# Loads of tokens, keys, values and weight pieces issued from ScalarE's queue instead of SyncE's in an attention and mixture-of-experts layer

**Profile.** The page is one execution under the profiler, slowest core; times in us unless marked ns, Lnnn a source line. Parts: engine busy times, 40 slices in busy tenths (PEclk is TensorE's granted clock), DMA queues, the critical chain, the costliest instruction groups (busy, mean ns, idle before and its releaser), DMA issues.

```text
span 1487.3 us, 24376 instructions
## 1 busy us (share of the span) xinstructions
PE 1423.2 (96%) x8624; PEld 1261.2 (85%) x8624; DVE 1031.4 (69%) x1682; ACT 774.3 (52%) x2029; POOL 189.0 (13%) x200
## 2 busy tenths in 40 slices
PE   7999988999999999999999999999999799999995
PEld 6888877999889899989899998989998578898884
DVE  4422237777787777787877778787777768776767
ACT  4212216555565655565655556555555534777770
POOL 0000000000000000000000000000004313777760
PEclk9999999999999999999999999999999999999998
DMA  7576545334453443364433445353332500987619
GB/s 257 160 234 170 138 160 178 121 122 135 147 180 123 144 137 120 123 182 159 136 118 121 143 142 176 121 168 117 121 122 72 184 30 20 313 289 256 191 43 339
DMA packets 189622, 230.98 MB, mean 155 GB/s; under 512 B 22675, under 2 KB 123063, under 8 KB 185418
## 3 DMA queue, kind: packets, MB, share of 16 engines
q1 hardware_dynamic: 179530, 212.77, 45.3%
q0 software_dynamic: 9984, 16.82, 3.5%
HBM read 161.85 MB, written 83.36 MB: 165 GB/s over the span
## 4 chain that ended last, share of the span: by engine, by line
PE 61%; DVE 8%; DMA 5%; issue 5%; ACT 4%; POOL 3%; SPq 0%; ACTq 0%; POOLq 0%; DVEq 0%
PE ps_q L84 7%; PE ps_y L85 7%; PE ps_y L86 7%; PE ps_y L84 7%; PE ps_q L86 7%; PE ps_q L85 7%; PE ps_s L1077 5%; PE ps_o L84 2%; DMA slots_y<-y_out,slot_row 2%; PE ps_s L1079 2%; PE ps_o L86 2%; PE ps_o L85 2%; PE bank L84 2%; POOL slots_y L1693 2%; PE bank L86 2%
## 5 line engine op out<-in xcount | busy, mean ns | idle before, releaser
L84 PE MATMUL ps_q<-xt,wq_hi 128*128 128x256 f32 x1024 | 297.6, 291 | 4.4 <-PEq L119 4.4
L85 PE MATMUL ps_q<-xt,wq_lo 128*128 128x256 f32 x1024 | 290.6, 284 | 0.0
L86 PE MATMUL ps_q<-xt,wq_hi 128*128 128x256 f32 x1024 | 290.2, 283 | 0.0
L894 ACT ACTIVATE s_sb<-s_sb,nmax 128x128 f32<-128x128 f32 x512 | 200.0, 393 | 134.4 <-DVE nmax L983 134.3
L880 ACT ACTIVATE s_cross<-ps_s 128x512 f32<-128x512 f32 x128 | 76.4, 597 | 263.2 <-PE ps_s L1079 263.2
L85 PE MATMUL ps_y<-wo_hi,o_lo 128*128 128x512 f32 x512 | 204.0, 398 | 0.0
L86 PE MATMUL ps_y<-wo_lo,o_hi 128*128 128x512 f32 x512 | 203.6, 398 | 0.0
L84 PE MATMUL ps_y<-wo_hi,o_hi 128*128 128x512 f32 x512 | 203.2, 397 | 0.0
L84 PEld LDWEIGHTS ps_q<-xt,wq_hi 128*128 128x128 f32 x1024 | 196.8, 192 | 5.0 <-issue 4.8
L85 PEld LDWEIGHTS ps_q<-xt,wq_lo 128*128 128x128 f32 x1024 | 197.1, 192 | 0.0
L86 PEld LDWEIGHTS ps_q<-xt,wq_hi 128*128 128x128 f32 x1024 | 196.8, 192 | 0.0
(11 more groups left out here) (261 smaller groups left out, 3149.4 us busy)
## 6 DMA issues: line engine op xcount, KB each, us to landing
xt<-x_scratch SPq DMA_DIRECT2D x32, 1024.0 KB, 5.5
p_table<-p_blocks SPq DMA_DIRECT2D x128, 256.0 KB, 2.0
p_lo<-p_table SPq DMA_DIRECT2D x512, 64.0 KB, 2.2
w_raw<-in_L_ffn_ew SPq DMA_DIRECT2D x93, 256.0 KB, 3.8
v_full<-v_out SPq DMA_DIRECT2D x64, 128.0 KB, 2.6
k_full<-k_out SPq DMA_DIRECT2D x16, 512.0 KB, 2.8
w_raw<-in_L_xattn_Wq SPq DMA_DIRECT2D x16, 512.0 KB, 5.7
kt_raw<-k_full SPq DMA_DIRECT2D x32, 256.0 KB, 2.8
```

The source lines that it names most:

```text
L84: pe.matmul(out, w_hi, x_hi, start=first, stop=False)
L85: pe.matmul(out, w_lo, x_hi, start=False, stop=False)
L86: return pe.matmul(out, w_hi, x_lo, start=False, stop=last)
L894: last = act.activation(s_sb[:, i], s_sb[:, i], ACT.Exp, bias=nmax[:, i:i + 1], accum_out=sums[:, i:i + 1])
```

**Old kernel.**

| | us |
|---|---|
| median of 3 runs | 1489.2 (1489.16 to 1489.25) |
| profiled execution: its own time | 1489.02 |
| its span, first to last instruction | 1487.3 |
| TensorE busy (matmul) | 1423.2 (96%) |
| VectorE busy | 1031.4 (69%) |
| ScalarE busy | 774.3 (52%) |

**Computes.**

```python
def _L0_xattn_ref(latents, context, Wq, Wk, Wv, Wo):
    ...
    hidden_states = jnp.concatenate([context, latents], axis=1)
    q = (latents @ Wq).reshape(b, q_len, N_KV_HEADS, N_GROUPS, HEAD_DIM)
    k = (hidden_states @ Wk).reshape(b, kv_len, N_KV_HEADS, HEAD_DIM)
    v = (hidden_states @ Wv).reshape(b, kv_len, N_KV_HEADS, HEAD_DIM)
    scores = jnp.einsum('bqhgd,bkhd->bhgqk', q, k) * scale
    attn = jax.nn.softmax(scores.astype(jnp.float32), axis=-1).astype(q.dtype)
    out = jnp.einsum('bhgqk,bkhd->bqhgd', attn, v)
    return out @ Wo

x = x + jnp.tanh(g_xattn[0]) * _L0_xattn_ref(_layernorm(x, axis=-1), ctx_4096, ...)
x = x + jnp.tanh(g_ffn[0]) * _L0_ffn_ref(_layernorm(x, axis=-1), ...)
```

**Patch.** The functions that load pieces, tokens, keys and values take the engine as an argument. After the first loads, which stay on SyncE, they are issued by ScalarE in each step, between its copy of the cross scores (s_cross) and its copy of the returned probabilities (p_hi), with the same waits before them. SyncE is left with the store and the four loads of the probabilities. Some loads stand one step later than before: tokens of the odd quad at j = 4 instead of 3, pieces 6 and 7 at j = 4 instead of 3, keys at 2 and 6, values at 3 and 7, pieces 2 to 5 at j = 2 to 5.

```diff
+        def load_piece(eng, g, i):
+            if not (first(g) and i < 2):
+                eng.wait_ge(w_lo_made, PIECES * g + i - 1)
+            src = wq_v[g, :, :, 256 * i:256 * i + 256] if i < 4 else wo_v[g, :, 2 * i - 8:2 * i - 6, :]
+            eng.dma_start(piece_raw(i), src).then_inc(raw_in[i % 2], 16)
...
         def sync(sp):
...
-            def octet(t, o, g):
-                fetches = not at_end(t)
-                for j in range(8):
-                    m, q = 8 * t + j, 2 * t + j // 4
-                    after = (2 * o + j // 4 + 2) % 8
-                    more = q + 2 < QUADS * NKV
-                    if j == 0:
-                        sp.wait_ge(queries, 4 * q + 4)
-                        if more:
-                            load_xt(after, 0)
-                        if fetches and o == 3:
-                            load_piece(g, 0)
-                            load_piece(g, 1)
-                    if m >= 1:
-                        load_p(m - 1)
-                    store_p(m)
-                    common["sync_extra"](sp, m)
-                    if j == 3 and q + 3 < QUADS * NKV:
-                        sp.wait_ge(queries, 4 * q + 8)
-                        load_xt((after + 1) % 8, 1)
-                    if j % 4 == 1 and more:
-                        sp.wait_ge(k_lo_made, q + 2)
-                        load_kt(g, after)
-                    if j % 4 == 2 and more:
-                        sp.wait_ge(v_lo_made, q + 2)
-                        load_vt(g, after)
-                    if t == 0 and j < 2:
-                        load_piece(0, 6 + j)
-                    if fetches and o == 3 and 1 <= j <= 4:
-                        load_piece(g, j + 1)
-                    if fetches and o == 0 and j == 3:
-                        load_piece(g, 6)
-                        load_piece(g, 7)
-            for t in range(4 * NKV):
-                octet(t, t % 4, (t + 1) // 4)
+            for m in range(STEPS):
+                if m >= 1:
+                    load_p(m - 1)
+                store_p(m)
+                common["sync_extra"](sp, m)
             load_p(STEPS - 1)
...
+            def loads(act, t, j, o, g):
+                q = 2 * t + j // 4
+                after = (2 * o + j // 4 + 2) % 8
+                fetches = not at_end(t)
+                if j == 0 and q + 2 < QUADS * NKV:
+                    act.wait_ge(queries, 4 * q + 4)
+                    load_xt(act, after, 0)
+                if j == 4 and q + 2 < QUADS * NKV:
+                    act.wait_ge(queries, 4 * q + 4)
+                    load_xt(act, after, 1)
+                if j % 4 == 2 and q + 2 < QUADS * NKV:
+                    act.wait_ge(k_lo_made, q + 2)
+                    load_kt(act, g_of(q + 2), after)
+                if j % 4 == 3 and q + 2 < QUADS * NKV:
+                    act.wait_ge(v_lo_made, q + 2)
+                    load_vt(act, g_of(q + 2), after)
+                if t == 0 and j in (1, 2):
+                    load_piece(act, 0, 5 + j)
+                if fetches and o == 3:
+                    if j == 0:
+                        load_piece(act, g, 0)
+                        load_piece(act, g, 1)
+                    if 2 <= j <= 5:
+                        load_piece(act, g, j)
+                if fetches and o == 0 and j == 4:
+                    load_piece(act, g, 6)
+                    load_piece(act, g, 7)
...
             def step(s, o, g):
...
                     act.activation(s_cross[:], ps_s[:, :, 1], ACT.Copy).then_inc(cross_copied, 1)
+                    loads(act, s.t, j, o, g)
                 if s.pv:
                     act.wait_ge(p_in[j % 2], 64 * (4 * s.t + j // 2))
```

More of the change, by code:

```diff
@@ L750, in stage_two, with load_xt, load_kt, load_vt @@
                              "o_lo_made": o_lo_made}
-        def sync(sp):
[L753 to L767, removed]
+        def load_piece(eng, g, i):
[3 more added lines that the diff above has]
+            eng.dma_start(piece_raw(i), src).then_inc(raw_in[i % 2], 16)
+        def load_xt(eng, quad_in_head, parity):
+            eng.dma_start(f32(xt[parity][:]), scratch["x"][quad_in_head]).then_inc(xt_in[parity], 16)
+        def load_kt(eng, g, quad_in_head):
+            eng.dma_start(kt_raw[:].rearrange("p b k -> p (b k)"), scratch["k_full"][g, quad_in_head]).then_inc(kt_in, 16)
+        def load_vt(eng, g, quad_in_head):
+            eng.dma_start(vt_raw[:], scratch["v_full"][g, quad_in_head]).then_inc(vt_in, 16)
+        def sync(sp):
             def store_p(m):
@@ L783, in sync @@
             for i in range(2, 6):
-                load_piece(0, i)
+                load_piece(sp, 0, i)
                 if i == 3:
-                    load_kt(0, 0)
-                    load_xt(1, 1)
-                    load_vt(0, 0)
+                    load_kt(sp, 0, 0)
+                    load_xt(sp, 1, 1)
+                    load_vt(sp, 0, 0)
                 if i == 5:
                     sp.wait_ge(k_lo_made, 1)
-                    load_kt(0, 1)
+                    load_kt(sp, 0, 1)
@@ L793, in sync @@
                     sp.wait_ge(v_lo_made, 1)
-                    load_vt(0, 1)
-            def octet(t, o, g):
-                fetches = not at_end(t)
-                for j in range(8):
-                    m, q = 8 * t + j, 2 * t + j // 4
-                    after = (2 * o + j // 4 + 2) % 8
-                    more = q + 2 < QUADS * NKV
-                    if j == 0:
-                        sp.wait_ge(queries, 4 * q + 4)
-                        if more:
-                            load_xt(after, 0)
-                        if fetches and o == 3:
-                            load_piece(g, 0)
-                            load_piece(g, 1)
-                    if m >= 1:
-                        load_p(m - 1)
-                    store_p(m)
-                    common["sync_extra"](sp, m)
-                    if j == 3 and q + 3 < QUADS * NKV:
-                        sp.wait_ge(queries, 4 * q + 8)
-                        load_xt((after + 1) % 8, 1)
-                    if j % 4 == 1 and more:
-                        sp.wait_ge(k_lo_made, q + 2)
-                        load_kt(g, after)
-                    if j % 4 == 2 and more:
-                        sp.wait_ge(v_lo_made, q + 2)
-                        load_vt(g, after)
-                    if t == 0 and j < 2:
-                        load_piece(0, 6 + j)
-                    if fetches and o == 3 and 1 <= j <= 4:
-                        load_piece(g, j + 1)
-                    if fetches and o == 0 and j == 3:
-                        load_piece(g, 6)
-                        load_piece(g, 7)
@@ L834, in sync @@
-            for t in range(4 * NKV):
-                octet(t, t % 4, (t + 1) // 4)
+                    load_vt(sp, 0, 1)
+            for m in range(STEPS):
[3 more added lines that the diff above has]
+                common["sync_extra"](sp, m)
             load_p(STEPS - 1)
@@ L871, in values_hi, with g_of @@
                 act.activation(vt[quad_parity][:, :, 0], vt_raw[:], ACT.Copy).then_inc(v_hi_made, 1)
+            def loads(act, t, j, o, g):
[25 more added lines that the diff above has]
+                    load_piece(act, g, 7)
+            def g_of(quad):
+                return quad // QUADS
             def step(s, o, g):
```

**Estimate beforehand.** TensorE was taken to bound the attention, idling only in 8.3 us of waits for p_lo. The sum was 1489.2 - 1.4 + 4.8 + 1.0 = 1493.6 us, range 1485.5 to 1501.

**Outcome.** New time over old: 1.0057, so slower.

The changed kernel takes 1496.4 us (median), the kernel before 1489.2 us: slower by a ratio of 1.0057, 95% interval 1.0038 to 1.0076. The profiled execution of the changed kernel took 1494.68 us, its span 1492.9 us; the span of the one before was 1487.3 us.

A forecast was written before the change was run, and what follows sets the result against it.

The forecast's parts named there:

- the tokens start 1.6 us later at each change of key head: At three changes of key head: tokens move behind s_cross, the last Wo piece lands 1.6 us later, 4.8 us lost.
- the 1.4 us of waits outside the changes of key head are won: Elsewhere in attention: returning probabilities no longer queue behind tokens and pieces on SyncE, 1.4 us won.
- three issues in a row on ScalarE delay p_hi: At three steps j = 0 of o = 3: issues overrun p_hi's 0.93 us free by some 0.3 each, 1 us lost.
- the way to the other side: Two queues land pieces before ScalarE wants them; all 8.3 us of waits go, about 1481 us; faster by over 0.2%: 0.18.

**Why the prediction was right in direction, and where its steps missed.**

Right: TensorE bounds the attention stage, and the change makes it pay through its waits for the low part of the probabilities (p_lo). Between 270 and 1120 us of the profiled executions they grew from 8.3 to 12.0 us. The forecast was 1493.6 us, slower by 4.4; measured were 1496.4 us, slower by 7.2, within the range. That the total came so near is in part luck: two terms of the sum were too large, by 2.3 and 1.0 us, and stood in for one of the wrong sign, by 2.6 us, and for one that was left out, 1.7 us.

Main cause: transfers that someone is about to wait for land later, because a megabyte of tokens now leaves 1.0 us later than before: right ahead of the weight pieces in ScalarE's queue, and beside the probabilities in SyncE's. Where the key head changes, the last piece of Wo stands behind the tokens; its split by ScalarE and VectorE then holds up the next step's scores and with them TensorE. With the last two pieces of Wo merely put ahead of the tokens in that queue the kernel took 1488.2 us, a ratio of 0.9994 to the kernel before instead of 1.0057: the whole loss is gone on balance. With the tokens issued 3.66 us ahead of the copy of the cross scores, still by ScalarE, it took 1485.7 us, 0.9967. Both edits put the changes of key head better than they were before, by 2.7 and 4.1 us in one trace of each; the first leaves the other part of the loss, in the octets (8 steps each) that fetch Wq, where it is.

That other part, 2.0 us in the changed kernel's trace, is the lateness of the tokens: with these alone put back on SyncE it falls to 0.5. In the six kernels traced whose tokens leave there with the copy of the cross scores, the octets that fetch Wq are 1.3 to 2.8 us longer than before, and in the four whose tokens leave earlier there, 0.5 us at most. At one step of such an octet the probabilities' last load took 8.13 us instead of 7.20. A return to the old order at the three changes of key head alone left a ratio of 1.0026, with 0.2 us more at the key heads and 2.3 us more in these octets.

Step by step:

- Forecast: the tokens start 1.6 us later at each change of key head, and the last piece lands as much later, 4.8 us in all. The mechanism was right, the sizes off. The tokens were only 1.0 us later against the copy of the cross scores, since they leave with the start of that copy and not with its end (490.63 and 490.62 us). TensorE's waits there grew by 2.5 us (6.9 to 9.4) and not 4.8: the last piece was split 1.46 and 1.62 us later at two changes, and 0.55 us earlier at the one where SyncE's issue of the tokens alone had taken 2.15 us before.
- What the sum left out: time at the lower clock. After the longest wait, 3.4 us, the granted clock was 0.72 over the next 6 us, which is 1.7 us of work at full speed. The changed kernel has two such losses in the stage, the kernel before one. From step 6 of the stage to step 110 the changed kernel's trace is 6.3 us longer: 3.7 us of waits, 1.7 us of clock, 0.9 us not accounted for. In eight of the nine other kernels traced, waits and clock added up in the same way give the change of this stretch to within 0.6 us, in the ninth to within 1.4. Why the medians moved by somewhat more, 7.2 us, is not shown.
- Forecast: the 1.4 us of waits outside the changes of key head are won, because the probabilities no longer queue behind tokens and pieces. This step failed: those waits grew to 2.6 us. A queue of its own gave the probabilities no share of the transfer engines of its own; their load of 8.13 us had no token or piece ahead of it in its queue, but tokens and two pieces beside it in the other.
- Forecast: three issues in a row on ScalarE delay p_hi (ScalarE's copy of the high part of the probabilities) at three steps, 1 us lost. The delay came, 0.98 us at such a step (0.50 us behind the copy of the cross scores before, 1.48 after), just over the 0.93 us that were free. It is not seen in the time: with all issues moved behind that copy, which starts again after 0.50 us, the ratio was 1.0058.
- Forecast as the way to the other side: two queues move the bytes faster than one. It did not happen: the last Wo piece was split later at two of the three changes.

What stays open: why the last piece is late at the changes of key head even when the tokens are in time. Tokens put back on SyncE, alone, left 1.0042 and 3.0 us more at the key heads; in the kernel before, late tokens alone cost 0.2% (1.0021 held back on SyncE at the key heads, 1.0020 issued by ScalarE everywhere). The probabilities that now run beside the last piece are the suspect, but holding them until that piece is issued gave 1.0083 with the tokens late and 1.0018 with the tokens in time, with 6.5 and 2.8 us more at the key heads, so they are not shown to be it. Put behind the piece in one queue they were tried only together with the tokens' old place, and there the key heads lost 0.2 us.

**What to carry to other kernels.**

Before a load is moved to another engine's queue, look at what it will stand ahead of there, and at what the old queue, free of its waits, will now issue earlier: a large load without urgency belongs behind the small one that an engine will wait for, or so early that it is over. A second queue did not get the loads out of each other's way here: with the tokens back on SyncE, 1.3 us ahead of the pieces on ScalarE, the last piece was split 9.14 us behind the copy of the cross scores, and 7.82 us when both went through SyncE's queue. And in a kernel whose TensorE hardly waits, look behind each new long wait for a stretch at the lower clock: here one cost 1.7 us on top of a wait of 3.4.

**What the runs showed of the hardware.**

- An issue on ScalarE took no longer than on SyncE (medians: tokens 0.33 us against 0.43, keys and values 0.33 against 0.34). It did not wait for the end of the activation that stands ahead of it in the program: it left with that one's start (490.63 and 490.62 us), and with the issues put behind p_hi the tokens left at 488.76 us, 0.40 us before p_hi started.
- After a wait of TensorE of 1.8 to 3.6 us the granted clock was at 1.2 GHz for some microseconds in several of these traces, but not after each of them. In the changed kernel it stayed at 1.00 from 480 to 544 us with a wait of 2.58 us, and fell behind one of 1.77 us (0.79 from 744 to 752 us); with the tokens back on SyncE it stayed at 1.00 behind a wait of 3.03 us. The length of the wait alone did not decide it here.
